# Attention on one core: value gathers issued one step ahead instead of two, with two small moves at the start

## The edit

The gathers that step v issues are now those for step v+1, into the buffer of that step, and they wait for the row copy and the values' split that go with that buffer. Step 0 issues none, and step 62 issues those for step 63. SyncE waits for the last stores of the first layer in step 1 instead of step 0. In step 1 alone, ScalarE copies the new key before it copies the weights.

```diff
@@ sync
-                if st.fixed and st.value == 0:
+                if st.fixed and st.value == 1:
                     sp.wait_ge(shared.s_st[1], 16 * B)
@@ scalar
-                if st.has(0, CHUNKS - AHEAD):
-                    (wait for raw, copy to w_hi)
-                elif st.fixed and 0 <= st.value < STEPS:
-                    act.sem_inc(ev["w_hi_out"], 1)
+                def weights_hi():
+                    (the same)
+                if not (st.fixed and st.value == 1):
+                    weights_hi()
                 if st.has(0, STEPS) and not (st.fixed and st.value == 0):
                     act.wait_ge(ev["kn_put"], st.past())
                     nc.scalar.copy(kt_hi[:, L:KEYS], ring[1][:, 0:S]).then_inc(ev["kn_hi"], 1)
+                if st.fixed and st.value == 1:
+                    weights_hi()
@@ gpsimd
-                def next_gather():
-                    at = st.number(lambda v: (v + 2) * CT)
-                    nc.gpsimd.tensor_copy(rows[i0][:, :], row_table[:, bass.ds(at, CT)]).then_inc(ev["rows_out"], 1)
-                    pool.wait_ge(ev["rows_out"], st.past())
-                    pool.wait_ge(ev["v_out"], st.past())
+                def next_gather(d):
+                    u = st.parity(d)
+                    at = st.number(lambda v: (v + d) * CT)
+                    nc.gpsimd.tensor_copy(rows[u][:, :], row_table[:, bass.ds(at, CT)]).then_inc(ev["rows_out"], 1)
+                    pool.wait_ge(ev["rows_out"], st.past(d - 2))
+                    pool.wait_ge(ev["v_out"], st.past(d - 2))
                     st.hold()
-                    gather_values(nc, t, rows[i0], vraw[i0], s_v[i0])
+                    gather_values(nc, t, rows[u], vraw[u], s_v[u])
 ...
                 if st.fixed and st.value == 0:
                     values_split(0)
-                elif st.has(0, STEPS) and st.has(2, STEPS):
-                    next_gather()
+                elif st.has(0, STEPS) and st.has(1, STEPS):
+                    next_gather(1)
                 (divide the probabilities of this step)
                 if st.has(1, STEPS) and not (st.fixed and st.value == FIRST):
                     values_split(1)
-                if st.fixed and st.value == 0:
-                    next_gather()
```

More of the change, by code:

```diff
@@ L1212, in body @@
                     nc.scalar.copy(kt_hi[:, 0:L], kraw[i0][:, :]).then_inc(ev["kc_hi"], 1)
-                if st.has(0, CHUNKS - AHEAD):
[L1215 to L1219, removed]
-                elif st.fixed and 0 <= st.value < STEPS:
-                    act.sem_inc(ev["w_hi_out"], 1)
+                def weights_hi():
+                    if st.has(0, CHUNKS - AHEAD):
+                        act.wait_ge(s_raw[st.parity()], st.loads())
+                        act.wait_ge(ev["proj"], st.past())
+                        act.wait_ge(ev["wo_done"], st.past(-3))
+                        at = st.number(lambda v: ((v + AHEAD) >> 3 & 1) * WCOLS + ((v + AHEAD) & (B - 1)) * WC)
+                        nc.scalar.copy(w_hi[:, bass.ds(at, WC)], raw[i1][:, :]).then_inc(ev["w_hi_out"], 1)
+                    elif st.fixed and 0 <= st.value < STEPS:
+                        act.sem_inc(ev["w_hi_out"], 1)
+                if not (st.fixed and st.value == 1):
+                    weights_hi()
                 if st.has(0, STEPS) and not (st.fixed and st.value == 0):
```

## What the kernel has to compute

```python
q = rope(rmsnorm(x @ Wq), pos); k = rope(rmsnorm(x @ Wk), pos); v = x @ Wv   # 32 query heads, 8 key heads, D = 128
kc = k_cache[block_table].reshape(bsz, L, HK, D)      # L = 16 pages * 32 = 512
vc = v_cache[block_table].reshape(bsz, L, HK, D)
k_all = concatenate([kc, k], axis=1); v_all = concatenate([vc, v], axis=1)   # 640 keys
scores = einsum('bqhd,bkhd->bhqk', q, repeat(k_all)) * SCALE                 # masked beyond cache_seqlens
probs = softmax(scores)
o = einsum('bhqk,bkhd->bqhd', probs, repeat(v_all))
out = einsum('bse,de->bsd', o.reshape(bsz, seqlen, HQ * D), Wo)
```

## The kernel as it stood

| what | before |
|---|---|
| median of 3 runs | 1235.98 us (1234.31 to 1239.93) |
| the profiled execution, its own time | 1234.82 us |
| its span | 1232.1 us |
| TensorE matmuls (PE) busy | 1191.4 us (97%) |
| VectorE (DVE) busy | 974.4 us (79%) |
| GpSimd (POOL) busy | 948.8 us (77%) |
| ScalarE (ACT) busy | 742.5 us (60%) |
| indirect gathers on POOL (line 186) | 256, busy 252.1 us, mean 985 ns |
| idle time of POOL just before them | 116.0 us |
| granted TensorE clock | 0.996 |

### One profiled run, no edit

The page is one execution under the profiler, slowest core; times in us unless marked ns, Lnnn a source line. Parts: engine busy times, 40 slices in busy tenths (PEclk is TensorE's granted clock), DMA queues, the critical chain, the costliest instruction groups (busy, mean ns, idle before and its releaser), DMA issues.

```text
span 1232.1 us, 30310 instructions
## 1 busy us (share of the span) xinstructions
PE 1191.4 (97%) x7096; PEld 1043.3 (85%) x7096; DVE 974.4 (79%) x2200; ACT 742.5 (60%) x1994; POOL 948.8 (77%) x1115
## 2 busy tenths in 40 slices
PE   6996999999999999999999999999999999999887
PEld 5985888888888888888888888888888888888765
DVE  6555888888888888888888888888888888788657
ACT  3225666666666666666666666666666666666522
POOL 2878888888888778887878888878888887888325
PEclk9999999999999999999999999999999999999999
DMA  7967443444444444444444444444444444442002
GB/s 285 321 228 232 120 115 106 120 123 121 123 111 108 116 125 121 121 117 108 111 125 121 121 117 110 110 125 122 120 117 115 104 125 120 122 117 76 18 18 102
DMA packets 203657, 155.22 MB, mean 126 GB/s; under 512 B 157161, under 2 KB 157290, under 8 KB 202610
## 3 DMA queue, kind: packets, MB, share of 16 engines
q1 hardware_dynamic: 191968, 130.35, 38.2%
q0 software_dynamic: 8192, 16.79, 4.7%
q10 hardware_dynamic: 3474, 7.81, 1.6%
HBM read 144.35 MB, written 10.51 MB: 126 GB/s over the span
## 4 chain that ended last, share of the span: by engine, by line
PE 83%; POOL 3%; DVE 2%; issue 2%; ACT 1%; POOLq 0%; DVEq 0%; ACTq 0%
PE slot L1073 17%; PE ring_pair L1042 11%; PE slot L162 7%; PE slot L160 7%; PE slot L161 7%; PE o_bank L160 6%; PE o_bank L161 6%; PE o_bank L162 6%; PE wo_bank L160 5%; PE wo_bank L162 5%; PE wo_bank L161 5%; PE ring_pair L1116 2%; POOL vraw L186 1%; POOL prob L1370 1%; PE ring_pair L1003 1%
## 5 line engine op out<-in xcount | busy, mean ns | idle before, releaser
L186 POOL DMA_INDIRECT vraw<-in_v_rows,rows x256 | 252.1, 985 | 116.0 <-issue 61.6
L1198 ACT CAST pt_hi<-ring_pair 128x512 fp32r<-128x512 f32 x320 | 187.1, 586 | 190.5 <-PE ring_pair L1042 189.8
L1370 POOL TENSOR_SCALAR prob<-prob,rsum 128x640 f32<-128x640 f32 x256 | 228.6, 909 | 60.4 <-DVE rsum L1487 60.3
L1258 ACT ACTIVATE prob<-score,nbias,rms 128x640 f32<-128x640 f32 x256 | 236.2, 922 | 41.3 <-DVE nbias L1481 41.1
L1409 DVE TENSOR_TENSOR pt_lo<-ring_pair,pt_hi 128x512 fp32r<-128x512 f32 x320 | 218.8, 684 | 48.8 <-ACT pt_hi L1198 48.6
L1477 DVE CUSTOM_DVE_ANT_0 score<-slot,mask 128x640 f32<-128x640 f32 x256 | 208.1, 813 | 1.5 <-ACT prob L1258 1.1
L1042 PE MATMUL ring_pair<-ident,prob 128*128 128x128 f32 x1280 | 191.6, 272 | 0.9 <-POOL prob L1370 0.9
L1042 PEld LDWEIGHTS ring_pair<-ident,prob 128*128 128x128 f32 x1280 | 156.8, 141 | 36.6 <-POOL prob L1370 1.7
L160 PE MATMUL slot<-w_hi,x1ts 128*128 (+1 forms) x512 | 178.3, 348 | 1.2 <-DMA x1ts<-x1t_scratch 1.2
L162 PE MATMUL slot<-w_hi,x1ts 128*128 (+1 forms) x512 | 172.8, 338 | 0.0
L161 PE MATMUL slot<-w_lo,x1ts 128*128 (+1 forms) x512 | 172.7, 337 | 0.0
(11 more groups left out here) (201 smaller groups left out, 2627.9 us busy)
## 6 DMA issues: line engine op xcount, KB each, us to landing
x1ts<-x1t_scratch SPq DMA_DIRECT2D x62, 512.0 KB, 3.8
raw<-in_weights SPq DMA_DIRECT2D x71, 320.0 KB, 2.9
mask<-mask_scratch SPq DMA_DIRECT2D x64, 320.0 KB, 3.3
kraw<-in_k_pages SPq DMA_DIRECT2D x1024, 16.0 KB
rope<-rope_scratch SPq DMA_DIRECT2D x64, 256.0 KB, 2.9
wc<-in_adapter_w SPq DMA_DIRECT2D x8, 1024.0 KB, 7.8
vraw<-in_v_rows,rows POOLq DMA_INDIRECT x256
x1t_scratch<-x1t ACTq DMA_DIRECT2D x5, 512.0 KB, 4.9
```

The source lines that it names most:

```text
L186: nc.gpsimd.indirect_dma_start(vraw[:, c, :], None, t["v_rows"], bass.IndirectOffsetOnAxis(rows[:, c:c + 1], 0)).then_inc(s_v, 16)
L1198: nc.scalar.copy(pt_hi[u][:, :], ring[kt % 2][:, :]).then_inc(ev[f"pt_hi_out{kt}"], 1)
L1258: nc.scalar.activation(prob[i0][:, h, :], score[h % 2][:, :], ACT.Exp, bias=nbias[:, h:h + 1], scale=rms[i0][:, h:h + 1], accum_out=psum_r ...
L1370: last = nc.gpsimd.tensor_scalar(prob[i0][:, h, :], prob[i0][:, h, :], rsum[:, h:h + 1], 1.0, ALU.mult, ALU.mult)
```

## Expected

The prediction took TensorE, busy 97%, to bound the 64 attention steps, with GpSimd second but in front at the start. Its terms, 4.2 + 1.2 = 5.4 us saved, gave 1230.6 us, range 1228.3 to 1233.8.

## Timing with the edit

Run time stayed within half a per cent, down by 0.47%.

| | before | after |
|---|---|---|
| median | 1235.08 us (1234.31 to 1239.93, 7 runs) | 1230.47 us (1228.80 to 1232.63, 7 runs) |
| profiled execution, its own time | 1234.82 us | 1232.45 us |
| its span | 1232.1 us | 1230.6 us |
| TensorE busy | 1191.4 us (97%) | 1193.2 us (97%) |
| GpSimd busy | 948.8 us (77%) | 951.1 us (77%) |

The ratio is 0.9953, 95% interval 0.9938 to 0.9968: the changed kernel is faster, by 4.0 to 7.7 us in the interval and by 4.6 us between the two medians. The profiled execution of the changed kernel is one of its slower ones, and the end of its span ran at a lower granted clock than that of before (0.83 from 1190 to 1200 us, against 1.00). From 1102.13 us on it took 128.5 us to its end, where before took 124.6 us from the same place. So the spans differ by 1.5 us only, and I compare stretches instead.

The account below looks back on a forecast made before the run.

Parts of the forecast that it names:

- The 4.2 us term: At the transposes of step 2's queries: TensorE's 4.2 us idle goes once GpSimd's gather block leaves step 0.
- The 1.2 us term: At step 2's activations: stores awaited one step later let them load about 2.7 us earlier, removing a 1.2 us TensorE wait.
- The key ahead of the weights: In step 1: copying the new key before the weights takes another short stall away, with no size given.
- GpSimd as the cap: In the first steps: GpSimd gives 5.92 us at most before it is in front of TensorE again.
- The steady step: In later steps: gathers land over 2 us before the split, TensorE keeps pace; if late, 0.5 us a step, 1255 us.

## Looking back

### Why the prediction was right, and where its terms were not

**Main cause.** In step 0, GpSimd copied row numbers and issued four gathers that nothing needed yet, 5.92 us, ahead of a sum that the next step's query transposes need. TensorE, the busiest engine, idled 4.2 us for it once. The change takes this block out, and the wait disappears. The kernel went from 1235.08 to 1230.47 us (ratio 0.9953). With the gathers changed alone it took 1229.95 us, where the kernel before took 1235.88 us beside it. With useless memsets of 5.54 us in the old place of the gathers, and the gathers left as changed, the wait was back with 3.5 us and the kernel took 1235.16 us, against 1230.59 us with one memset of 1.82 us there: 4.6 us for the wait and the slower clock behind it.

**What the wait does not explain.** On the chip of the memsets the kernel before took 1237.62 us, 7.0 us more than with one memset; so 2.5 us of the 7.0 are not the wait. On the other chip, with the four gathers put back at the end of step 0 and all later ones left as changed, the wait was 4.1 us and the kernel took 1233.78 us: 2.1 us under the kernel before, ratio 0.9980 (0.9967 to 0.9993), of the 5.9 us that the gathers alone gained there. By these medians, about a third of the gain comes from something else, and no trace shows where: up to 1100 us these two kernels take as long as the kernel before (1010.11 and 1009.97 against 1010.17 us).

**The 4.2 us term: right in kind, too small.** The prediction took only the idle time. The wait also brought the granted clock down: 0.76 on average over the 7 us from 121 us on, in which the idle time ends, so that the same matmuls behind it took 6.12 us before and 4.63 us after. In the two traces the wait was worth 4.20 + 1.49 = 5.7 us. The Trainium skill, in TensorE: Matmul & The Clock Gate, "What's actually happening", has an idle array fall to half its clock; the trace agrees, with 0.50 from 124 to 128 us in the kernel with the stores and the key moved and the gathers left as before, behind 4.3 us of idle time.

**The 1.2 us term: wrong.** The prediction said that awaiting the last stores one step later gets the activations of step 2 loaded some 2.7 us earlier, and so takes away a TensorE wait of 1.2 us. The load was issued earlier, at 1.52 us from the start of attention instead of 4.08, but the wait grew to 1.9 us: the first matmul on the activations came at 8.48 us instead of 7.82. It was issued behind the last stores and a 256 KB load of the scales. In the four other kernels that issue it early behind the scales (the stores and the key moved alone, the gathers of step 0 put back, three memsets, one memset), that matmul came at 8.1 to 8.8 us; with the scales moved behind the load, it came at 6.66 us and without a wait. The Trainium skill, in DMA: Bandwidth & Descriptors, "Queues, rings and completion order", says that each DMA engine takes up descriptors of a ring in order and that the signal of completion waits for the earlier writes of that engine; the moved load fits this, but no run here shows the rings themselves. Moving the stores and the key alone gave a ratio of 1.0011 (0.9997 to 1.0026). In the profiled execution the clock also fell behind this wait, which cost 1.55 us. That cost is not shown to be the wait's: in five of six variants of the kernel the clock had fallen before TensorE came to these matmuls (0.71 to 0.81 from 97 to 103 us).

**The key ahead of the weights: nothing seen.** The prediction gave this a short stall of TensorE, without a price. ScalarE no longer waits 1.6 us for the weights ahead of the key's copy. But TensorE's only wait between the key's and the queries' transposes, apart from the long one, was 0.8 us before and 0.9 us after. The move was not measured apart.

**The sum came out partly by luck.** Forecast: 4.2 + 1.2 = 5.4 us up to step 2. Measured there, in the two traces: +4.34 and +1.49 us from the wait and its clock, -0.66 and -1.55 us from the activations and theirs, 3.6 us in all, and 4.2 us near 1100 us. The errors have opposite signs. The forecast of 1230.6 us also started from a median of three runs, 1235.98 us, where seven gave 1235.08 us; so it met 1230.47 us although the medians differ by 4.6 us and not 5.4.

**GpSimd as the cap: right.** The prediction held that GpSimd could give 5.92 us at most before it was in front again. In the changed kernel it idled 1.67 us, waiting for VectorE, where the block had been, and reached the sum behind it 16.61 us from its memset instead of 20.77: 4.2 us sooner. With the activations early as well, 5.7 us were gained by 1100 us (1010.17 - 1004.51), just under the cap, and TensorE waited for GpSimd again, at most 1.1 and 1.0 us at a time.

**The steady step: right.** The fear was that gathers one step ahead land too late. Among GpSimd's waits from 97 to 1150 us there is none for gathered values, and in the step at 600 us the split follows the division at once. The set of gathers that moved to step 62 found room: before, GpSimd had idled 6.74 us there ahead of its division. From the key's transpose behind the long wait (129.18 us before, 124.38 us after) to the add near 1100 us it took 978.31 us before and 977.75 us after, so the steps neither lost nor gained much.

### What to carry to other kernels

Early work on an engine that is second in line is not free in the first steps of a pipeline: find what the leading engine waits for there, and move ahead of it only what that needs. A load issued earlier is not a load that lands earlier; look at what is queued ahead of it, and move that. Price a TensorE wait with the slower clock behind it, not by its idle time alone. When a forecast meets the result, check its terms all the same: here two of them were off, and the starting value too.

### What the runs showed of the hardware

- One wait of TensorE of about 4 us cost another 1.5 to 2.1 us through the granted clock. From the queries' transposes to the next key's transpose it took 6.12 us before, 6.76 us with the stores and the key moved alone, 6.21 us with the gathers of step 0 put back and 6.43 us with three memsets. Without the wait it took 4.63 us in the changed kernel and 4.65 us with the gathers alone changed.
- The clock also fell without such a wait. From 97 to 103 us TensorE had the same two waits, 1.2 and 1.4 us, in the kernel before (clock 1.00) and with the gathers alone changed (0.71).
- Kernels with the long wait also had a low mean clock over the whole run more often, but not equally often. It was 0.992 or less in 19 of the 40 timed runs with a listed clock of the kernel before, in 10 of 12 with the stores and the key moved alone, and in 3 of 12 each with the gathers of step 0 put back and with three memsets; of the 25 runs of kernels without the wait, in none. At 0.996 the kernel before took 1233.5 to 1234.6 us and the changed one 1228.8 to 1230.5 us. What sets this was not tested.
- VectorE's split of the weights in step 1 took 0.82 us before and 1.79 us after, where it ran beside GpSimd's sum of queries and keys; with the gathers alone changed it took 2.25 us. Beside GpSimd's memset, with one or three of them, it took 0.82 us.
